# A fused tokenizer, attention and expert block: V's transposes behind the contexts, the second pair's probabilities directly in front of the next scores, first bodies in another order

### Which function is being tuned?

```python
h = concat([layernorm(concat([cls, patches @ W + b]) + pos) * gamma + beta, txt], axis=1)   # 32 x 69 x 256
z = layernorm(h)
q, k, v = (z @ Wq, z @ Wk, z @ Wv)                       # 16 heads of 64
h = h + softmax(q @ k.T / 8 + position_bias) @ v @ Wo
z = layernorm(h)
logits = z @ gate_w                                      # 8 experts, the top 2 weighted by softmax
s = silu(z @ Wu[e]) * (z @ Wv[e])                        # 64 wide per expert
out = h + sum(w[e] * (s @ Wo[e]) for e in top2(logits))
```

### Which lines change?

V's transposes for the next round (`vback`) stand first behind the contexts in every round, and vT is made one round earlier than before. `behind` is gone: its jobs are in `first` or `between`, so the transposes of the second pair's probabilities are the last thing of a round on TensorE, directly in front of the next scores. In bodies -1 to 1 some jobs change rounds (`woa`, `xb`), and the weight pieces are split at other places on ScalarE and VectorE. The order in which ScalarE takes exponentials, VectorE sums and GpSimd makes low parts is moved to fit. No operation is added, removed or resized.

```diff
@@ -66,24 +66,31 @@
     f, a, k = b + 1, b, b - 1
     qk = list(zip(two("q", m + 2), two("k", m + 2))) or [(), ()]
     qk0, qk1 = (list(j) for j in qk)
-    v, vback = two("vT", m + 1), two("vback", m + 1)
+    v, vback = two("vT", m + 2), two("vback", m + 1)
     tok = [("tok", b + 3, 0)] if b + 3 < XTILES else []
     up = [both("u", k, i) + both("v", k, i) for i in range(FT)]
     xf = both("xf", f, 0, 1) if f > 0 else []
     wT = both("wT", k, 0) if k < LAST else []
+    xb = both("xb", k, 0, 1)
     if r == 0:
-        parts = (qk0 + both("aback", k, 0, 1) + qk1 + v + both("down", k - 1, 0), vback + both("down", k - 1, 1),
-                 both("xb", k, 0, 1) + both("yback", k - 1, 0, 1))
+        parts = (vback + both("aback", k, 0, 1) + qk0 + qk1 + v + both("down", k - 1, 0, 1),
+                 (xb if k else []) + both("yback", k - 1, 0, 1))
+    elif r == 1 and k == 0:
+        parts = (vback + qk0 + xb + qk1 + both("logit", k, 0) + up[0] + up[1] + v, up[2])
     elif r == 1:
-        parts = (qk0 + both("logit", k, 0) + up[0] + qk1 + up[1] + v, vback + up[2][:1], up[2][1:])
+        parts = (vback + qk0 + both("logit", k, 0) + up[0] + qk1 + up[1] + v, up[2])
+    elif r == 2 and k < 0:
+        parts = (vback + both("woa", a, 0) + xf + both("woa", a, 1), qk0 + qk1 + v)
     elif r == 2 and b < LAST:
-        parts = (v + wT + up[3] + xf + both("woa", a, 0), qk0 + vback, qk1 + both("woa", a, 1))
+        parts = (vback + wT + up[3] + xf + both("woa", a, 0), qk0 + qk1 + v + (both("woa", a, 1) if tok else []))
     elif r == 2:
-        parts = (v + wT + up[3] + both("woa", a, 0, 1), vback, [])
+        parts = (vback + wT + up[3] + both("woa", a, 0), both("woa", a, 1))
     elif b < 0:
-        parts = (qk0 + v + qk1 + tok, vback, [])
+        parts = (two("vT", m + 1) + qk0 + vback + qk1 + v + tok, [])
     else:
-        parts = (qk0 + tok + v + qk1, vback + both("wob", a, 0), both("wob", a, 1))
+        parts = (vback + qk0 + tok + qk1 + v + ([] if tok or b == LAST else both("woa", a, 1)), both("wob", a, 0, 1))
+    if b < 0 and r == 2:
+        parts = (qk0 + qk1, [])
     return [[j for j in part if j[0] == "tok" or 0 <= j[1] < GROUPS] for part in parts]
 
 
@@ -113,7 +120,7 @@
 
 
 
-EXP_BEHIND = {False: (("k", 1), ("k", 1), ("vT", 1), ("vT", 0)), True: (("k", 1), ("v", 0), ("u", 1), ("vT", 0))}
+EXP_BEHIND = {False: (("k", 1), ("k", 1), ("woa", 0), ("k", 1)), True: (("k", 1), ("v", 0), ("u", 1), ("k", 1))}
 
 
 def pairs_of(m):
...
@@ -702,7 +709,7 @@
             for b in BODIES:
                 for r in ROUNDS_OF[b]:
                     m = ROUNDS * b + r
-                    first, between, behind = round_jobs(b, r)
+                    first, between = round_jobs(b, r)
                     ahead = pairs_of(m + 1)
                     for p in ahead:
                         scores(p)
@@ -716,8 +723,6 @@
                         dense(*j)
                     if ahead:
                         probs_transposed(ahead[1])
-                    for j in behind:
-                        dense(*j)
             tail(LAST)
 
         @block.scalar
...
@@ -862,29 +867,38 @@
                 back, front = 0 <= b - 1 < GROUPS, 0 < b + 1 < GROUPS
                 for r in ROUNDS_OF[b]:
                     m = ROUNDS * b + r
-                    first, between, behind = round_jobs(b, r)
+                    first, between = round_jobs(b, r)
                     ahead = pairs_of(m + 1)
                     split = pieces_of.get((b, r), [])
+                    early = b == 0 and r < 2 or (b, r) == (1, 0)
+                    if early:
+                        piece(split[0])
                     for p in pairs_of(m):
                         context_high_part(p)
                     if b < 0 and r == 2:
                         piece(split[0])
-                    if ahead and r == 2:
+                    if early:
                         exp(ahead[0])
-                    if front and r == 2:
-                        rows_front(b + 1, b + 2)
                     for kind, g, i in first:
                         dense(kind, g, i)
-                        if ahead and r != 2 and (kind, i % 2) == ("k", 0):
+                        place = kind, i % 2
+                        if ahead and not early and place == (("vback", 1) if r == 2 else ("k", 0)):
                             exp(ahead[0])
-                        if back and r == 3 and (kind, i % 2) == ("k", 0):
-                            high_part(b - 1, 0)
+                            if front and r == 2:
+                                rows_front(b + 1, b + 2)
+                        if b < 0 and place == ("vback", 1):
+                            piece(split[0])
+                        if ahead and place == (("k", 0) if early else EXP_BEHIND[back][r]):
+                            exp(ahead[1])
+                            if split and (early or b < 0):
+                                piece(split[1])
+                            elif split:
+                                piece(split[0])
+                            if back and r == 3:
+                                high_part(b - 1, 0)
+                        if back and r == 3 and place == ("vT", 1):
                             high_part(b - 1, 1)
-                        if ahead and (kind, i % 2) == EXP_BEHIND[back][r]:
-                            exp(ahead[1])
-                            if split:
-                                piece(split[0])
-                    if back and r == 0:
+                    if b >= 2 and r == 0:
                         rows_back(b - 1, (0, 1)).then_inc(ln_out["back"], 1)
                     if back and r == 1:
                         gate_exp(b - 1)
@@ -898,15 +912,15 @@
                         probs_moved(ahead[0])
                     for j in between:
                         dense(*j)
-                    if b >= 0:
+                    if b >= 0 and not early:
                         for i in split[1:]:
                             piece(i)
                     if ahead:
                         probs_moved(ahead[1])
-                    for j in behind:
-                        dense(*j)
-                    if b < 0:
+                    if b < 0 and r == 2:
                         piece(split[1])
+                    if b == 1 and r == 0:
+                        rows_back(b - 1, (0, 1)).then_inc(ln_out["back"], 1)
                     if r == 0 and FIRST_SPLIT <= b + 3 < XTILES:
                         act.wait_ge(x_loaded[0], 16 * (b + 3))
                         act.wait_ge(dense_done, Job("tok", b + 2, 0).number + 1)
...
@@ -1255,36 +1271,51 @@
                         rows_text()
                     if ahead:
                         scores_biased(ahead[1])
-                    if r == 0:
+                    if r == 0 and b < 2:
+                        keys_summed(ahead[0])
                         if back:
                             dense("aback", b - 1, 0)
                             dense("aback", b - 1, 1)
-                        keys_summed(ahead[0])
+                        else:
+                            piece(split[0])
+                        keys_summed(ahead[1])
                         if back:
                             back_stats(b - 1)
-                        keys_summed(ahead[1])
-                        for i in split[:1]:
-                            piece(i)
+                            piece(split[0])
+                        piece(split[1])
                         if back:
                             shift_of("back", b - 1)
                             rows_back(b - 1, 2).then_inc(ln_out["back"], 1)
+                    elif r == 0:
+                        dense("aback", b - 1, 0)
+                        dense("aback", b - 1, 1)
+                        keys_summed(ahead[0])
+                        back_stats(b - 1)
+                        keys_summed(ahead[1])
...
+                            for i in split[1:]:
+                                piece(i)
                     if r == 3:
                         if ahead:
                             keys_summed(ahead[0])
                         mixes = 0 <= b - 1 < LAST
+                        if b < 0:
+                            piece(split[0])
+                        if tile and b >= 0:
+                            dense("tok", b + 3, 0)
                         if mixes:
                             mix_rows(b - 1, 0)
                             mix_rows(b - 1, 1)
-                        if tile and b >= 0:
-                            dense("tok", b + 3, 0)
                         if ahead:
                             keys_summed(ahead[1])
                         if mixes:
                             mix_rows(b - 1, 2)
                             mix_rows(b - 1, 3)
                         if b < 0:
-                            for i in split:
-                                piece(i)
+                            piece(split[1])
```

(33 more changed lines are left out.)

### What did one profiled run look like?

The page is one execution under the profiler, slowest core; times in us unless marked ns, Lnnn a source line. Parts: engine busy times, 40 slices in busy tenths (PEclk is TensorE's granted clock), DMA queues, the critical chain, the costliest instruction groups (busy, mean ns, idle before and its releaser), DMA issues.

```text
span 525.2 us, 13792 instructions
## 1 busy us (share of the span) xinstructions
PE 497.3 (95%) x5488; PEld 475.3 (90%) x5488; DVE 367.5 (70%) x813; ACT 292.4 (56%) x704; POOL 230.3 (44%) x240
## 2 busy tenths in 40 slices
PE   7897979989999999999999999999999999899995
PEld 6787869979989999999999999999999999899985
DVE  3756465857579695878678695878687794578573
ACT  3365555545655765466655665566655565566632
POOL 3334343333546254634555354534555353434422
PEclk9998799968999999999999999999999999899999
DMA  7533111300201102101201102101200101001100
GB/s 242 159 116 114 41 41 31 99 27 2 55 1 52 36 21 55 44 12 53 55 1 51 44 15 54 51 10 49 55 1 11 56 11 37 1 7 40 46 22 23
DMA packets 17005, 24.16 MB, mean 46 GB/s; under 512 B 1715, under 2 KB 13326, under 8 KB 16910
## 3 DMA queue, kind: packets, MB, share of 16 engines
q1 hardware_dynamic: 16696, 22.82, 15.4%
q10 hardware_dynamic: 246, 0.46, 0.2%
HBM read 19.74 MB, written 4.58 MB: 46 GB/s over the span
## 4 chain that ended last, share of the span: by engine, by line
PE 52%; DVE 17%; issue 10%; POOL 10%; ACT 8%; DMA 1%; DVEq 0%; ACTq 0%; POOLq 0%
PE psD L466 12%; PE psD L468 10%; PE psD L467 10%; PE psP L588 4%; PE psD L606 4%; PE psP L595 4%; PE psD L516 3%; DVE act_f L980 3%; POOL prob L1387 3%; POOL act_f L1372 3%; POOL prob L1381 3%; DVE prob L1173 2%; DVE mx L1178 2%; DVE sm L1187 1%; DVE ctxT_lo L925 1%
## 5 line engine op out<-in xcount | busy, mean ns | idle before, releaser
L1381 POOL TENSOR_TENSOR prob<-prob,mx 69x552 f32<-69x552 f32 x64 | 70.9, 1108 | 174.8 <-DVE mx L1178 174.8
L466 PE MATMUL psD<-XT_hi,Wqkv_hi 128*128 128x276 f32 x384 | 119.3, 311 | 4.2 <-DVE tokx L946 1.5
L468 PE MATMUL psD<-XT_hi,Wqkv_lo 128*128 128x276 f32 x384 | 113.1, 295 | 0.0
L467 PE MATMUL psD<-XT_lo,Wqkv_hi 128*128 128x276 f32 x384 | 112.3, 293 | 0.0
L1387 POOL TENSOR_TENSOR prob<-prob,rc 69x552 f32<-69x552 f32 x64 | 77.8, 1216 | 45.5 <-DVE rc L1189 45.4
L466 PEld LDWEIGHTS psD<-XT_hi,Wqkv_hi 128*128 128x128 f32 x384 | 74.1, 193 | 8.3 <-DVE tokx L946 2.6
L467 PEld LDWEIGHTS psD<-XT_lo,Wqkv_hi 128*128 128x128 f32 x384 | 74.1, 193 | 0.1
L468 PEld LDWEIGHTS psD<-XT_hi,Wqkv_lo 128*128 128x128 f32 x384 | 73.7, 192 | 0.0
L1173 DVE TENSOR_TENSOR prob<-psP,bias 69x552 f32<-69x552 f32 x64 | 46.2, 722 | 30.3 <-PE psP L588 30.1
L1187 DVE TENSOR_REDUCE sm<-prob 69x8 f32<-69x552 f32 x64 | 46.0, 718 | 21.5 <-ACT prob L786 21.5
L791 ACT CAST ctxT_hi<-psD 128x276 fp32r<-128x276 f32 x64 | 24.9, 390 | 57.1 <-PE psD L606 54.4
(11 more groups left out here) (221 smaller groups left out, 1181.4 us busy)
## 6 DMA issues: line engine op xcount, KB each, us to landing
gate_rows<-spread SPq DMA_DIRECT2D x14, 276.0 KB, 4.1
xt<-xp SPq DMA_DIRECT2D x9, 384.0 KB, 3.9
out<-gate_rows SPq DMA_DIRECT2D x7, 276.0 KB
stage<-wqkv SPq DMA_DIRECT2D x5, 384.0 KB, 4.3
h_res<-h SPq DMA_DIRECT2D x4, 276.0 KB
xt<-h SPq DMA_DIRECT2D x4, 276.0 KB
pos_rows<-posx SPq DMA_DIRECT2D x8, 128.0 KB, 3.9
text<-txt SPq DMA_DIRECT2D x8, 128.0 KB, 4.1
```

What stands on the lines that cost most here:

```text
L466: pe.matmul(out_ap, w[0], x[0], start=first, stop=False)
L467: pe.matmul(out_ap, w[0], x[1], start=False, stop=False)
L468: return pe.matmul(out_ap, w[1], x[0], start=False, stop=last)
L1381: pool.tensor_tensor(pr[:], pr[:], mx[m % 2][:].unsqueeze(2).to_broadcast((S, 2 * GB, S)), ALU.subtract).then_inc(shifted, 1)
```

### What were the times without the change?

| | |
|---|---|
| median of 3 runs | 523.3 us (522.26 to 524.57) |
| profiled execution | 526.89 us, span 525.2 us |
| granted TensorE clock, mean | 0.973 |
| TensorE (PE) busy | 497.3 us (95%) |
| VectorE (DVE) busy | 367.5 us (70%) |
| ScalarE (ACT) busy | 292.4 us (56%) |
| GpSimd (POOL) busy | 230.3 us (44%) |

### Did it help?

Run time went up by 2.4%.

The changed kernel takes 535.19 us (median; 533.82 to 537.75) against 522.78 us for the kernel before: ratio 1.024, 95% interval 1.019 to 1.029, so slower by 12.4 us. The prediction was 520 us, in 511 to 529.

The account below looks back on a forecast made before the run. The prediction took TensorE to bound the kernel, so a new order could only win waits or clock. It summed 523.3 - 8.5 - 5.1 + 10.1 = 519.8 us, said 520, range 511 to 529.

Parts of the forecast that it names:

- that wait's sum, 10.1 us: Second pair's scores wait until ScalarE has moved the second probabilities: 0.36 us in each of 28 rounds, 10.1 us lost.
- the waits for vT: Steady bodies: V's transposes no longer stand just behind the copy of vT, so 3.7 + 1.4 = 5.1 us of waits go.
- the sum for the later bodies: Steady bodies: 5.1 us of waits for vT gained, 10.1 us lost waiting for the second probabilities.
- the first bodies, 8.5 us: First bodies: the reorder gives late work more time and wins half of the 17 us of waits and clock, 8.5 us.
- The 17 us: First bodies, 39 to 65 and 104 to 130 us: TensorE idle 5.8 us, low clock costing 11 us.
- The other side: First bodies keep their waits and low clock while every round pays the new wait: 528.3 us; slower had chance 0.28.

### Why was the prediction wrong?

The measured outcome: slower by 12.4 us, 535.19 against 522.78. The main cause is in the bodies from 2 on: by the traces they take 378.6 us from the start of body 2 to the end, against 364.7 before and 365.1 with the new first bodies alone and the old order behind them. There the new order makes TensorE wait at three places: for ScalarE's copy of the second probabilities, for the rows that ScalarE normalizes for the expert layer (xn), and for VectorE, which enters round 2 late. Three edits of the order, with no work taken away, brought these bodies to 366.6 us, 12.0 of the 13.5 us, and the kernel to 520.69 us, ratio 0.9988 to the kernel before.

- **Right: what bounds the kernel, and the kind of the new wait.** The prediction said that only waits and clock can be won, and that the second pair's scores would wait for ScalarE's copy of the second probabilities, 0.36 us a round. The score products of a round went from 1.22 to 1.58 us, and back to 1.22 with a job put behind the second transposes again.
- **Mis-sized: that wait's sum, 10.1 us.** It was multiplied by 28 rounds as if each stood on the path. With the wait taken away, rounds 0, 1 and 3 got shorter by 0.36, 0.31 and 0.22 us, and round 2 by 0.05, since TensorE's wait for VectorE grew there in its place (for ctxT_lo, the low part of a context, from 2.1 to 3.6 us in 130 to 490 us). The bodies from 2 on fell by 2.9 us, or 5.0 us without a cost that this edit had at the end.
- **Right: the waits for vT go.** 5.1 us of them are in the trace before and none after.
- **The step that failed: the sum for the later bodies held only those two terms.** What the move shifts on the other engines had one sentence and no price. Two such waits, together 9.7 us, are about twice the copy's 5.0. The first is for xn. It stood behind ScalarE's copy of down 0, the first half of the expert layer's last product, and TensorE had V's transposes, down 1 and the second transposes to do until it needed xn. Now xn stands behind the copy of down 1 and TensorE has only the first transposes to do: 1.06 us of waiting a body. Putting xn ahead of that copy alone gave 5.4 us. The second is for VectorE. V's transposes, 0.85 us ahead of the logits, pushed VectorE's choice of the top two experts and with it VectorE's start of the next round: it began round 2 2.20 us after the score products instead of 1.33. Putting V's transposes of that one round behind the first expert products brought it back to 1.36 and the bodies from 2 on down by 4.3 us.
- **Mis-sized: the first bodies, 8.5 us.** They gave 2.6 us (519.55 against 522.19, ratio 0.995, 0.9922 to 0.9977, with the new first bodies alone). The 17 us that were halved came from one profiled execution with a mean clock of 0.973; it took 526.89 us, above all three timed runs of the same kernel (522.26 to 524.57). That it was worse than usual could be seen then.
- **The other side was named and too small.** The strongest way to slower was put at 528.3 us. It had the right direction and the right remark, that V's transposes leave VectorE less time, but it counted the wait for the copy alone.

What stays open is 0.6 us of round 2. It stayed when the three edits were made together, and when VectorE took the last expert product (u 3) earlier: TensorE's wait for that product's bank fell from 3.7 to 0.8 us, a wait for the first probabilities of 1.3 us came, and the round took 16.07 us instead of 16.08. The other moves of the change, the exponentials on ScalarE and the low parts on GpSimd, were not undone by themselves.

The Trainium skill, page "Perfetto Trace Analysis", section "Optimizing Scalar/DVE Operations", says that ScalarE and VectorE can make gaps on other engines though they aren't saturated. The trace agrees: ScalarE is busy for 56% of the span, and idle for 1.12 us right before the copy that held xn. The page's remedy is to break instructions up; here a change of place did it.

The Trainium skill, page "TensorE: Matmul & The Clock Gate", section "Terms", puts the cost of the low clock at the time spent there times the missing share of the clock. By that the mean clock of 0.973 in the profiled execution before stands for about 14 us of 525, an estimate from the page's rule. By the same rule the usual clock of the kernel before, 0.984 in the middle of 13 runs, stands for about 8 us, and that with the new first bodies, 0.992, for about 4. That agrees in direction with the 2.6 us measured where 8.5 were expected; the size is not shown, since idle time changed too.

### What carries over to other kernels?

When a job moves on the bounding engine, follow each engine's list to the next place where the bounding engine waits for it: here an idle ScalarE with xn's inputs ready still waited for the copy that stood ahead in its list. A price per wait holds only in rounds where no other engine is later than that wait, so multiply it by those rounds alone. Before clock losses of one profiled execution are counted as gain, compare its time and its clock with the timed runs.

### What did the runs show of the hardware?

A wait of about 1.1 us near the end of this kernel cost more than itself in two runs and not in a third. With a job put behind the second transposes again, TensorE waited 1.09 us in the last body, and the granted clock, which had been full, fell in the same stretch. Windows of that run:

```profile
486.30:493.00 6.70, 6.70 (x100) 6.29 (x99) 5.82 (x15) 4.16 (x10) 3.83 (x4) 1.00 0.02 6
493.00:498.00 5.00, 3.63 (x29) 3.49 (x28) 0.81 (x2) 1.66 (x4) 2.06 (x3) 0.80 0.47 113
498.00:503.00 5.00, 5.00 (x58) 4.67 (x57) 2.96 (x7) 2.33 (x7) 1.18 (x2) 0.85 0.01 3
```

The changed kernel, without that wait, kept clock 1.00 there, and its end was 2.1 us shorter (41.0 us against 43.2). With the three edits together, which hold this one, the wait of 1.09 us and the fall came again (clock 0.66 from 485 to 490 us, an end of 43.2 us). But with V's transposes of round 1 later and u 3 earlier, TensorE waited 1.15 us for the first probabilities in the last body, from 493.8 to 495.0 us, and the clock stayed at 1.00; the end took 41.9 us. So such a wait doesn't always lower the clock; what decides is not shown.
